# Index lists begun sooner, gate and up in one run, and GpSimd's last-norm steps for four tiles at once, in a one-core kernel for a patch-embedding, spectral-mixing and mixture-of-experts tower

## The edit

The last norm's four GpSimd steps are made for tiles 0 to 3 and 4 to 7 at once, then for 8 and 9, and for 10; the transposes of the normed tiles follow three pairs behind instead of two. Scores go to other banks, the first scores come ahead of the last two groups of transposes, and a small Sigmoid ahead of time loads ScalarE's table. The transposes of the scores move to the ninth round of the search, with the first base product behind them, so that the first shared unit stands ahead of them. Shared units go chunk by chunk; GpSimd's products for them come ahead of its splitting of the scores. The counts above the threshold are summed over the tiles on VectorE, so that one matmul replaces eleven. Base products use four banks instead of two. The index lists are made for groups of 2, 4, 4, 4 and 2 experts instead of four groups of 4. In the expert loop gate and up of all six column tiles run as one piece (all full-row products, then all split-row ones), the transposes of the next expert come before the down product of the last one, and the very last down product is one piece.

```diff
@@ -86,21 +86,32 @@
 F_LEN = 6 * TP
 
 
-GX = 4
+
 GC = 32
+LISTS = [(0, 2), (2, 6), (6, 10), (10, 14), (14, 16)]
 CHUNKS = [(0, 395), (395, 395), (790, N - 790)]
 UNITS = 9
+BASE_BANK = [4, 5, 1, 3]
+SCORE_BANK = [1, 3, 5]
 
 UNITS_BEFORE = [min(i + 1, UNITS) for i in range(ROUNDS + 1)]
 NCOL = 5
 
 PAIRS = [(q, min(q + 2, NT)) for q in range(0, NT, 2)]
 NPAIR = len(PAIRS)
+
+
+LAST_OF = {1: (0, 4), 3: (4, 8), 4: (8, 10), 5: (10, NT)}
 GROUPS = [(0, 4), (4, 8), (8, NT)]
 XK = [(0, 2), (2, 4), (4, 8), (8, 9), (9, NT)]
 
 
 ACT_STATS = 8
+
+
+def list_of(e):
+
+    return [a <= e < b for a, b in LISTS].index(True)
 
 
 def columns(t):
@@ -243,7 +254,9 @@
         R = sb("R", [NP, NT, E * NCOL + GC], BF16)
         Rv = R[:, :, 0:E * NCOL].rearrange("p t (e k) -> p t e k", k=NCOL)
         lists = sb("lists", [P, CAP])
-        idxf = sb("idxf", [P, GX, 2, NCOL])
+        idxf = sb("idxf", [P, 4, 2, NCOL])
+        gts = sb("gts", [NP, E], BF16)
+        warm = sb("warm", [P, 1])
         idn = sb("idn", [P, E, 2], U32)
         idm = sb("idm", [P, E, 2], U32)
         sc1 = sb("sc1", [P, E, 2])
@@ -455,9 +468,16 @@
             inv_std(2, *GROUPS[2], "mv3_done", "rs3")
             spectrum(1)
             for q in range(NPAIR):
-                inv_std(3, *PAIRS[q], "mv4_done", "rs4", whole=q < NPAIR - 2)
+                if q in LAST_OF:
+                    inv_std(3, *LAST_OF[q], "mv4_done", "rs4", whole=q < NPAIR - 2)
                 if q + 2 < NPAIR:
                     spectrum(q + 2)
+
+            for q in range(UNITS):
+                f, (c0, n) = q % 3, CHUNKS[q // 3]
+                pool.wait_ge(s["shu_done"], q + 1)
+                g_.tensor_tensor(hsT[:, f, c0:c0 + n], sg[:, q % 2, 0:n], ug[:, q % 2, 0:n],
+                                 ALU.mult).then_inc(s["shh_done"], 1)
 
             pool.wait_ge(s["st_out"], 1)
             own(g_.tensor_copy(Rv[:, :, :, 2], stok[:, :, :]))
@@ -470,12 +490,6 @@
             own.settle()
             g_.tensor_copy(Rv[:, :, :, 4], sres[:, :, :]).then_inc(s["R_done"], 1)
 
-            for q in range(UNITS):
-                c0, n = CHUNKS[q % 3]
-                pool.wait_ge(s["shu_done"], q + 1)
-                g_.tensor_tensor(hsT[:, q // 3, c0:c0 + n], sg[:, q % 2, 0:n], ug[:, q % 2, 0:n],
-                                 ALU.mult).then_inc(s["shh_done"], 1)
-
             out_rows = out.rearrange("b l d -> (b l) d")
 
             def row_list(ap):
@@ -503,7 +517,7 @@
             gather(1)
             for e in range(2, E + 3):
                 if e < E:
-                    pool.wait_ge(s["idx_done"], e // GX + 1)
+                    pool.wait_ge(s["idx_done"], list_of(e) + 1)
                     pool.wait_ge(s["xg_T"], e - 1)
                     gather(e)
                 if e == 3:
@@ -589,35 +603,39 @@
             def scored(c):
                 act.wait_ge(s["sc_ps"], c + 1)
                 c0, n = CHUNKS[c]
-                a_(S[:, c0:c0 + n], bank[c][:, 0:n], ACT.Sigmoid).then_inc(s["sc_out"], 1)
+                a_(S[:, c0:c0 + n], bank[SCORE_BANK[c]][:, 0:n], ACT.Sigmoid).then_inc(s["sc_out"], 1)
 
             for q in range(NPAIR):
-                normalise(3, *PAIRS[q], "rs4", q + 1, "x3_done")
+                normalise(3, *PAIRS[q], "rs4", sum(e < q for e in LAST_OF) + 1, "x3_done")
                 if q:
                     evac_x3(q - 1)
+                if q == 3:
+
+
+                    a_(warm[:, :], cst[:, C_SIG:C_SIG + 1], ACT.Sigmoid)
             evac_x3(NPAIR - 1)
             for c in range(3):
                 scored(c)
+
+            for q in range(UNITS):
+                act.wait_ge(s["shg_ps"], q + 1)
+                n = CHUNKS[q // 3][1]
+                if q >= 2:
+                    act.wait_ge(s["shh_done"], q - 1)
+                a_(sg[:, q % 2, 0:n], bank[q % 2][:, 0:n], ACT.Silu).then_inc(s["shs_done"], 1)
+                a_(ug[:, q % 2, 0:n], bank[2 + q % 2][:, 0:n], ACT.Copy).then_inc(s["shu_done"], 1)
+
+            def evac_lists(g):
+
+                act.wait_ge(s["list_ps"], g + 1)
+                m = (LISTS[g][1] - LISTS[g][0]) * GC
+                a_(lists[0:m, :], bank[6][0:m, 0:CAP], ACT.Copy).then_inc(s["list_sb"], 1)
 
             act.wait_ge(s["pool_const"], 1)
             act.wait_ge(s["st_ps"], 1)
             stp = bank[7][:, 0:NT * E].rearrange("p (t e) -> p t e", e=E)
             a_(stok[:, 0:NT - 1, :], stp[0:NP, 0:NT - 1, :], ACT.Copy)
             a_(stok[0:NLAST, NT - 1, :], stp[0:NLAST, NT - 1, :], ACT.Copy).then_inc(s["st_out"], 1)
-
-            for q in range(UNITS):
-                act.wait_ge(s["shg_ps"], q + 1)
-                n = CHUNKS[q % 3][1]
-                if q >= 2:
-                    act.wait_ge(s["shh_done"], q - 1)
-                a_(sg[:, q % 2, 0:n], bank[q % 2][:, 0:n], ACT.Silu).then_inc(s["shs_done"], 1)
-                a_(ug[:, q % 2, 0:n], bank[2 + q % 2][:, 0:n], ACT.Copy).then_inc(s["shu_done"], 1)
-
-            def evac_lists(g):
-
-                act.wait_ge(s["list_ps"], g + 1)
-                a_(lists[:, :], bank[6][:, 0:CAP], ACT.Copy).then_inc(s["list_sb"], 1)
-
             evac_lists(0)
 
             def gathered(e, k):
@@ -632,40 +650,39 @@
 
             act.wait_ge(s["shh_done"], UNITS)
             evac_lists(1)
-            act.wait_ge(s["shd_ps"], NT)
             gathered(0, 0)
             silu(0, 0)
+            silu(0, 1)
             gathered(1, 1)
-            silu(0, 1)
-
-            def copy_rest(e, k):
-
-
-                act.wait_ge(s["o_done"], e + 1)
+
+            def copy_rest(e, k, last=0):
+
+
+                act.wait_ge(s["o_done"], e + 1 + last)
                 for i in range(4):
                     ins = a_(rest[:, k, i * QD:(i + 1) * QD], rest_ps[i * QG:i * QG + RC, :], ACT.Copy)
                 ins.then_inc(s["rest_done"], 1)
 
             def step(e, k, last=False, group=None):
                 silu(e, 0)
+                silu(e, 1)
+                if not last:
+                    gathered(e + 1, 1 - k)
                 if group is not None:
                     evac_lists(group)
                 copy_rest(e - 1, 1 - k)
-                if not last:
-                    gathered(e + 1, 1 - k)
-                silu(e, 1)
 
             step(1, 1)
             step(2, 0)
             step(3, 1, group=2)
             step(4, 0)
             step(5, 1, group=3)
-            step(6, 0)
+            step(6, 0, group=4)
             with act.Fori(3, E // 2 - 1) as i:
                 step(i * 2 + 1, 1)
                 step(i * 2 + 2, 0)
             step(E - 1, 1, last=True)
-            copy_rest(E - 1, 1)
+            copy_rest(E - 1, 1, last=1)
 
         @block.vector
         def _(dve):
@@ -843,7 +860,7 @@
             def base_add(t):
                 dve.wait_ge(s["shd_ps"], t + 1)
                 n = columns(t)
-                v.tensor_tensor(h[0:n, t, :], h[0:n, t, :], bank[4 + 3 * (t % 2)][0:n, 0:D],
+                v.tensor_tensor(h[0:n, t, :], h[0:n, t, :], bank[BASE_BANK[t % 4]][0:n, 0:D],
                                 ALU.add).then_inc(s["base_done"], 1)
 
             dve.wait_ge(s["st_out"], 1)
@@ -851,16 +868,19 @@
             Tb = bank[7][0:NP, TB0:TB0 + E].unsqueeze(1).to_broadcast([NP, NT, E])
             v.tensor_tensor(eqb[:, :, :], stok[:, :, :], Tb, ALU.is_equal).then_inc(s["eq_done"], 1)
             v.tensor_tensor(gtb[:, :, :], stok[:, :, :], Tb, ALU.is_gt).then_inc(s["eq_done"], 1)
+            dve.wait_ge(s["eq_done"], 2)
+            with nc.allow_low_precision(reason="counts of at most 11"):
+                v.tensor_reduce(gts[:, :], gtb[:, :, :].rearrange("p t e -> p e t"), mybir.AxisListType.X,
+                                ALU.add).then_inc(s["eq_done"], 1)
             base_add(0)
             dve.wait_ge(s["a_ps"], 1)
             flat = lambda x: x[:, :, :].rearrange("p t e -> p (t e)")
-            v.scalar_tensor_tensor(flat(selb), bank[1][0:NP, 0:NT * E], float(CAP), flat(eqb), ALU.is_le,
+            v.scalar_tensor_tensor(flat(selb), bank[0][0:NP, 0:NT * E], float(CAP), flat(eqb), ALU.is_le,
                                    ALU.mult).then_inc(s["seq_done"], 1)
             dve.wait_ge(s["seq_done"], 1)
             v.tensor_tensor(flat(selb), flat(selb), flat(gtb), ALU.add).then_inc(s["sel_done"], 1)
-            base_add(1)
             dve.wait_ge(s["c_ps"], 1)
-            v.tensor_tensor(flat(postok), bank[5][0:NP, 0:NT * E], flat(selb), ALU.mult).then_inc(s["pos_done"], 1)
+            v.tensor_tensor(flat(postok), bank[2][0:NP, 0:NT * E], flat(selb), ALU.mult).then_inc(s["pos_done"], 1)
             dve.wait_ge(s["pos_done"], 1)
 
             def choice(j):
@@ -872,14 +892,15 @@
 
             def read_idx(g):
 
-                a, b = g * GX, (g + 1) * GX
+                a, b = LISTS[g]
                 dve.wait_ge(s["idx_ps"], g + 1)
                 for hf, (_, n) in enumerate(PART):
-                    own(v.tensor_copy(idxf[0:n, :, hf, :],
```

(192 more changed lines are left out.)

## The computation

```python
h = tok(x)                                   # patches (32 x 37 tokens), norm, matmul, norm, cls row: (32, 37, 192)
h = h + ssm_by_fft(layernorm(h))             # long convolution over the 37 tokens
h = h + ffn(layernorm(h))

def ffn(hidden_states):                      # n = 1184 tokens, d = 192, E = 16, capacity 148
    x = hidden_states.reshape(n, d)
    scores = sigmoid(x @ gate_weight.T)
    topk_score, topk_ids = top_k(scores.T, capacity)      # each expert picks its 148 tokens
    xg = x[topk_ids]
    gate = silu(einsum('ecd,efd->ecf', xg, Wg))           # f = 768
    up = einsum('ecd,efd->ecf', xg, Wu)
    out = einsum('ecf,edf->ecd', gate * up, Wd) * topk_score[..., None]
    y = zeros((n, d)).at[topk_ids.reshape(-1)].add(out.reshape(-1, d))
    shared = silu(x @ Ws_g.T) * (x @ Ws_u.T) @ Ws_d.T     # f = 384
    return y + shared
```

## Where the time went without the edit

| what | value |
|---|---|
| time, median of 3 runs | 298.66 us (298.46 to 300.37) |
| the profiled execution: own time, span | 300.29 us, 298.5 us |
| TensorE busy (matmul) | 247.9 us, 83% |
| VectorE, ScalarE, GpSimd busy | 142.6, 98.1, 139.6 us |
| mean granted TensorE clock | 0.942 of full speed |
| last norm and spectrum, one pair of tiles | 3.57 us (GpSimd's spectrum adds begin at 72.66, 76.24, 79.81 us) |
| the ten rounds of the search | 93.58 to 119.7 us |
| first index list ready | 136.4 us |
| first transpose of gathered rows on TensorE | 144.14 us |
| one expert in the loop (two halves, down, transposes) | 8.77 us |
| TensorE busy in 200 to 230 us, DMA share there | 30.00 of 30 us, 0.79 |

### Its profile

The page is one execution under the profiler, slowest core; times in us unless marked ns, Lnnn a source line. Parts: engine busy times, 40 slices in busy tenths (PEclk is TensorE's granted clock), DMA queues, the critical chain, the costliest instruction groups (busy, mean ns, idle before and its releaser), DMA issues.

```text
span 298.5 us, 7361 instructions
## 1 busy us (share of the span) xinstructions
PE 247.9 (83%) x3085; PEld 193.3 (65%) x3085; DVE 142.6 (48%) x347; ACT 98.1 (33%) x237; POOL 139.6 (47%) x155
## 2 busy tenths in 40 slices
PE   0499946497779996967899999989999999999960
PEld 0498936142345442956688888878888888888840
DVE  1499979979832888357253452122122222222220
ACT  2797912733356333000123223123232232323220
POOL 4223662458952644005446535564555665552352
PEclk9999995759979999779999999999999999999995
DMA  7999793000120000001357867767778877787311
GB/s 214 301 310 341 246 343 133 9 0 1 58 71 2 0 0 0 2 17 55 97 164 182 218 232 222 240 144 231 248 212 246 246 201 205 240 254 191 82 17 16
DMA packets 17548, 44.72 MB, mean 150 GB/s; under 512 B 3018, under 2 KB 11332, under 8 KB 15476
## 3 DMA queue, kind: packets, MB, share of 16 engines
q1 hardware_dynamic: 12468, 40.08, 41.3%
q0 software_dynamic: 4352, 3.64, 8.0%
q10 hardware_dynamic: 704, 0.67, 0.9%
HBM read 40.67 MB, written 3.71 MB: 149 GB/s over the span
## 4 chain that ended last, share of the span: by engine, by line
PE 64%; DVE 16%; POOL 8%; DMA 5%; issue 4%; ACT 1%; POOLq 1%; SPq 1%; DVEq 0%; ACTq 0%
PE bank L1189 10%; PE fw L1171 10%; PE fw L1178 10%; PE fw L1173 8%; PE bank L1162 5%; DMA ring<-in_xtok 4%; PE bank L1122 3%; PE bank L1198 3%; DVE RA L868 2%; PE fw L1069 2%; PE fw L1067 2%; DVE st L685 2%; PE fw L1068 2%; DVE RB L754 2%; PE bank L1104 1%
## 5 line engine op out<-in xcount | busy, mean ns | idle before, releaser
L496 POOL DMA_INDIRECT out<-co,idn x32 | 48.3, 1510 | 60.4 <-DVE co L916 38.3
L908 DVE TENSOR_TENSOR conv<-conv,fw 128x444 f32<-128x444 f32 x32 | 19.7, 617 | 77.7 <-ACT conv L631 77.7
L487 POOL DMA_INDIRECT co<-x3d,idm x32 | 33.9, 1059 | 31.6 <-DVE scs L887 18.5
L1171 PE MATMUL fw<-conv,ring 128*128 128x148 f32 x192 | 43.2, 306 | 0.6 <-ACT conv L626 0.6
L631 ACT ACTIVATE conv<-fw 128x444 f32<-128x444 f32 x32 | 17.3, 542 | 69.7 <-PE fw L1180 69.7
L1173 PE MATMUL fw<-conv,ring 128*128 128x148 f32 x192 | 39.8, 289 | 0.0
L1189 PE MATMUL bank<-ring,conv 128*32 128x192 f32 x768 | 34.6, 328 | 0.0
L1178 PE MATMUL fw<-conv,ring 64*128 64x148 f32 x192 | 32.6, 303 | 0.0
L1180 PE MATMUL fw<-conv,ring 64*128 64x148 f32 x192 | 32.6, 303 | 0.0
L1171 PEld LDWEIGHTS fw<-conv,ring 128*128 128x128 f32 x192 | 29.7, 189 | 3.5 <-issue 2.3
L1173 PEld LDWEIGHTS fw<-conv,ring 128*128 128x128 f32 x192 | 30.3, 190 | 0.0
(11 more groups left out here) (178 smaller groups left out, 421.3 us busy)
## 6 DMA issues: line engine op xcount, KB each, us to landing
ring<-in_Wexp SPq DMA_DIRECT2D x16, 1152.0 KB, 5.9
ring<-in_Wexp SPq DMA_DIRECT2D x16, 576.0 KB, 3.8
RA<-in_xT SPq DMA_DIRECT2D x2, 1344.0 KB, 16.4
ring<-in_xtok SPq DMA_DIRECT2D x2, 672.0 KB, 9.2
ring<-in_xtok SPq DMA_DIRECT2D x1, 1344.0 KB, 18.4
RA<-in_xT SPq DMA_DIRECT2D x1, 1008.0 KB, 19.5
wsh<-in_Wsh SPq DMA_DIRECT2D x1, 864.0 KB, 15.5
x3d<-u SPq DMA_DIRECT2D x5, 168.0 KB, 2.1
```

What stands on the lines that cost most here:

```text
L487: g_.indirect_dma_start(out=xg[0:n, e % 2, hf, :], out_offset=None, in_=x3d, in_offset=row_list(idm[0:n, e, hf:hf + 1])).then_inc(gath[e % ...
L496: g_.indirect_dma_start(out=out_rows, out_offset=row_list(idn[0:n, e, hf:hf + 1]), in_=ob[0:n, e % 2, hf, :], in_offset=None, compute_op=A ...
L908: v.tensor_tensor(hT[:, k, 3 * hf:3 * hf + 3, :].rearrange("p f c -> p (f c)"), sg[:, hf, :], bank[2 * hf + 1][:, 0:3 * CAP], ALU.mult).th ...
L1171: t_.matmul(G[:, c], w[:, WG + a:WG + a + P], xgT[:, k, 0, :], start=(f == 0), stop=False, skip_group_check=True)
```

## On the chip

Run time went down by 3.3%.

The changed kernel takes 289.72 us in the median of 4 runs (288.73 to 291.16), against 298.56 for the kernel before (298.41 to 300.37): a ratio of 0.967, 95% interval 0.962 to 0.972. The profiled execution took 291.16 us, with a span of 289.2 us.

A forecast was written before the change was run, and what follows sets the result against it. TensorE is hardly idle from about 145 us, so the expert phase's start and the time per expert count: 298.7 - 12 (run-up) - 3 (loop) + 1.5 (lists, copy) + 2.7 (tail) = 288 us; predicted 287.5 us, 282 to 293.

The forecast's parts named there:

- the run-up: Everything ahead of the first expert: scores, search's round 0, norm and the stretch after the search, together 12 us sooner.
- the rest: Expert loop and tail: 3 us left of the loop's gain, against 1.5 us and 2.7 us of added cost.
- the wait of the search's first small matmul: Search, round 0: it waited 1.66 us behind the first shared unit and the score transposes; removing this gives about 2 us.
- the stretch after the search: Search's end to first expert's transpose: base product done early, one matmul for eleven, four banks; 6.5 us sooner.
- The norm's term: Norm ahead of the search: fewer GpSimd steps take its period per pair from 3.6 us to VectorE's 3.2; about 1.3 us.
- The scores' term: Ahead of the search: first scores, 2.3 us between two groups of transposes, move into TensorE's idle time; about 2 us.
- The loop: Expert loop, 8.77 us an expert: joining the halves saves 6.4 us in all, about half lost, 3 us left.
- two changes fewer between full-row and split-row products: Each expert's gate and up: joined halves remove two changes, each with a drain of some 0.2 us; 0.4 us each.
- 3 less 1.5: Loop's 3 us left, less 1.5 us for a fifth list group and an uncovered copy at the start.
- half of the gain lost to late weights: Loop: down weights (3.8 us) and next gate and up weights (5.9 us) issued together; about half of 6.4 us lost.
- The end: Tail: the last scatter waits for the one before, whose product comes one half of gate and up later; plus 2.7 us.

## Review

### Why the forecast of 11 us saved was right, and where its steps were off

**The main cause.** The kernel is 3.3% faster because its first expert begins 9.5 us sooner (its transposes at 134.64 us instead of 144.14), while everything from there to the end takes as long as before (154.6 us against 154.4). The forecast had 12 us from the run-up, which is all that stands ahead of the first expert, and 1.2 us lost in the rest; the runs gave 9.5 and 0.2, so the two misses partly cancel. With the old expert loop put back alone (gate and up in two halves) the kernel still took 0.976 of the time before, against 0.967.

**The run-up was forecast at 12 us and gave 9.5.** Two of its terms held in size. The first was the wait of the search's first small matmul behind a shared unit and the score transposes, forecast at 2 us. The unit now begins at 91.84 us, ahead of the search, and the transposes come later: the wait fell from 1.66 to 0.21 us, and the search takes 1.6 us less. This is by the two traces; no run puts it back. The other was the stretch after the search, forecast at 6.5 us; it gave 6.9: 1.5 until the tokens are numbered and 5.4 from there to the first transpose. With the numbering alone put back it took 6.79 us again instead of 5.31 and the kernel took 0.981 of the time before instead of 0.967; with the index lists made for four experts at a time again the first transpose came 15.4 us after the numbers instead of 12.2 (ratio 0.972, its interval overlaps); with two banks instead of four for the shared expert's down products 14.8 us (ratio 0.970, unclear). These shares overlap, since each part alone leaves another chain to wait for. The 6.9 us hold some luck: by estimate 1.4 of them come from a stretch of 3.3 us in which the kernel before had a granted clock of 0.50 and the changed kernel 1.00. Whether the change caused that is not shown; in the two runs just named TensorE waited 2.20 and 1.68 us near that place, and the clock stayed at 1.00 behind it.

**The norm's term, 1.3 us, was the step that failed.** The forecast had the stage paced by GpSimd's steps for each pair of tiles, then by VectorE, and left out TensorE's fixed order. The 1.3 us are there at the fifth of the stage's six adds: it comes 17.71 us after GpSimd's first spectral add, and 19.00 us with the steps pair by pair. But with four tiles normed at once the first of them come later, and TensorE, which has their transposes ahead of the last spectral product, waited 2.34 us for them; the sixth add came after 21.28 us, against 21.45 pair by pair. At the same granted clock of 1.00 the search began 28.6 us after the first spectral add with four tiles at once and 28.1 us with the steps made pair by pair, so the batch gained nothing; by these two profiles it cost 0.5 us.

**The scores' term, 2 us, fell short.** Together with the norm's it gave 1.0 of 3.3 us; with the 0.5 us of the batch taken out, some 1.5 by estimate. The first scores did move ahead of two groups of transposes. But the small Sigmoid put ahead brought a table load of 1.28 us at 85.62 us into ScalarE's path, ahead of the norm of tiles 8 and 9, which began at 87.03 instead of 85.71 us; this follows from the two timelines and was not tried by itself.

**The loop: the size was right, the reasons only in part.** Making gate and up in one run instead of two halves saves 0.39 us an expert (8.77 to 8.38), as forecast: 0.4 us for two changes fewer between full-row and split-row products, each with a drain of 0.2. This agrees with the Trainium skill's TensorEngine Tiling (Array Packing), section Key Properties, where a change of the tiling mode, not of the tile alone, drains TensorE. Over the thirteen experts from the third one's transposes to the last one's that is 5.1 us, and 1.4 arrived; the forecast had 3 less 1.5. Above thirteen times its undisturbed period the new loop spent 6.76 us (115.70 less 13 times 8.38), the old one 3.12 (two list groups and one wait of 1.02 us); the difference is the 3.6 us that did not arrive. Three things make it up. Weights that land late cost 2.0 us: TensorE waited 0.81 us for a load that took 8.42 us to land and 1.21 us for one that took 8.86. Loads of 8.1 and 8.6 us occur with the old loop too, and no wait with them; there TensorE needs the weights 8.5 us after the issue or later, in the new loop 7.7 us after it (medians). With the gate and up load issued ahead of the wait for the down product it needs them after 12 us, no such wait occurred, and thirteen experts took 113.3 us instead of 115.7 (114.4 in a second profile of the changed kernel). The turn of TensorE's hardware loop costs 0.47, 0.37 and 0.41 us, which the forecast did not have: the weights had landed 1.7 to 2.6 us before TensorE began, with the loop written out these waits went, and thirteen experts took 113.1 us. A third group of lists inside the loop costs about 1 us (9.34 us for that expert). Against these stands the old loop's wait of 1.02 us. The forecast had half of the gain lost to late weights alone and no price for the turn, so that the sizes met is in part luck. The old loop turned without a wait (periods of 8.77 and 8.78 us). That the matmuls issued ahead of the turn are now the shortest of the kernel, 48 of them in 0.51 us, is the likely reason and is argued only. The Trainium skill's Runtime: NRT & Kernel Launch, section Instruction fetch mechanics, says that a taken branch whose target is outside the present window stalls the fetch. By that rule the turn would have cost the old loop as well, and its trace shows none there; so the rule alone does not explain the difference.

**The end was forecast at 2.7 us lost and lost 1.9.** The last but one down product now comes behind both halves of the last gate and up, its scatter starts later, and the last scatter waits for it to land (it starts at 280.41 us). With the old loop this end took 24.3 us again instead of 26.2.

**What stays open.** The traces leave 1.5 us for gate and up in one run net of its end, as much as one wait of 1.59 us in the run with the old loop, whose cause is not known, and the timed ratios (0.976 and 0.967) have overlapping intervals. The two earliest steps of the run-up, the scores and the first round of the search, were read from traces and not put back alone. The changed kernel's times lie between 288.73 and 292.96 us, and why is not shown.

### What to carry to other kernels

When a stage of many small steps runs ahead of a long dense loop, count the stages on one clock, from event to event: here the whole gain was the moment at which the dense part could begin, and the same order change may free a bank, a compare and a transfer that each bound it a little. Look at the granted clock of each stretch before giving its whole difference to the change. Before batching an engine's small steps, ask which later work of another engine stands, in its fixed order, behind the first of the results. Merging the pieces of a loop also shortens the time between the release of a weight slot and its next use, and what is queued at the loop's turn; look at both before counting the saving.

### What the runs showed of the hardware beyond this

A turn of TensorE's hardware loop showed no wait where the work issued ahead of it were matmuls of gate and up (experts of 8.77 us), and 0.36 to 0.49 us at each of three turns where it was 48 products of 48 columns that take 0.51 us; written out, none. A load of 1152 KB from HBM landed in 5.9 us in the median when it went out 3.5 us behind one of 576 KB, and in 6.3 and 6.4 us when it went out within 0.9 us of it; single ones took 8.1 to 8.9 us in either order. ScalarE's load of a table took 1.28 us, and its next activation began 0.02 us after the end of it (86.92 us).
